# Products of probabilities and values for two groups back to back in units 8 and 2, with the second norm applied by ScalarE

## The chip, the cores and the metric

The kernel runs on one core of one Trainium2 chip. The metric is the device time of one execution in microseconds (us); the median of two runs of the kernel before is 211.42 us (211.34 to 211.49). Engines are called by the profile's names: PE (TensorE, the matmuls), PEld (its weight loads), DVE (VectorE), ACT (ScalarE), POOL (GpSimd) and SP (SyncE, here the issuer of nearly all DMAs; its queue is SPq).

## The reference

For 8 batches of 256 tokens with 128 features: a layer norm, causal cross attention with 16 heads of 8 features and a residual, then a second layer norm, a mixture of experts (2 shared, 16 routed, the best 4 of them by a softmax router) and a residual.

```
n1 = layernorm(x)
q, k, v = n1 @ Wq.T + bq, ctx @ Wk.T + bk, ctx @ Wv.T + bv     # 16 heads of 8
w = softmax(causal(q k^T / sqrt(8)));  x2 = x + (w v) @ Wo.T + bo
n2 = layernorm(x2)                                             # "the second norm"
p = softmax(n2 @ router.T);  gate = the four largest of p, zero elsewhere
out = x2 + sum_shared gelu(n2 up) down + sum_routed gate * gelu(n2 up) down
```

## The kernel before, in words

All engines are programmed by hand, each with its own in-order stream of instructions, and tied by semaphores. The attention is a software pipeline: the outer loop runs over 13 **turns**, and each turn has 12 **units** (0 to 11). In turn i a unit computes scores of batch i-1 for the row maxima (`max_unit`, L957, read by DVE at L815 and L821) and scores of batch i-2 for the exponentials (`exp_unit`, L978, read by ACT at L626 and masked by POOL at L462). Besides, each unit carries single steps of other batches: the projection of queries and keys of batch i in unit 1 (L1031, L1036), the values of batch i-1 in unit 9, and for older batches the rest of the attention and the router. A table `steps` (L297) gives each such step a lag in turns and a unit; `moved` (L305) has exceptions for batches 5 to 7 near the end, where turns from 9 on carry the chunks of the feed-forward part.

The 16 heads are 4 **groups** of 4. `pv` (L996) multiplies one group's probabilities by the values: eight instructions of 256 columns (L1006) and eight of 128 (L1009), four heads side by side in 32 columns of PE's array each. Two groups fill the bank BANK_PV; ACT copies it to `o_raw` (L601, `read_pv`). Before, the function `sums` puts the four groups of batch c in units 5, 8 and 11 of turn c+2 and in unit 1 of turn c+3, and ACT reads the bank in unit 9 and, for the second pair, in unit 1.

What follows the second read is a chain through DMAs. The row sums stand in `o_raw`; SP copies them to `den` (L408), DVE takes the reciprocal in unit 4 (step "recip", L846), SP spreads it (L415, `rden_h`), and PE, DVE and PE again form the attention output ("rden", "o"). DVE adds it to `x2` and takes its statistics (L863, L867), POOL computes the variance's power -0.5 (L499, L501), DVE applies the second norm in two instructions (step "norm2", L827), and PE transposes the result (step "xn2", L1060), which ACT reads (L648, L649).

The order of SP's queue in turn i matters here. It is fixed by L379 to L421, and every DMA in it stands behind the waits ahead of it:

```
load_ctx(i)                    # wait: values of batch i-2 computed
operands(i-1, half 1)          # six DMAs, L372
maxima(i-2, half 1)            # L377
den(i-3)   L408                # wait: second pv_read of batch i-3
num(i-3)   L410
rden_h(i-3) L415               # wait: the reciprocal of batch i-3 (den_inv)
operands(i, half 0)            # six DMAs, L372
maxima(i-1, half 0)            # L377: needed by unit 0's exp_unit of turn i+1
```

Unit 0 of the next turn waits on PE for the last two entries: `max_unit` for `op_in[0]` (L961), `exp_unit` for `m_in[0]` (L982).

Of the kernel before, what the change touches and what calls it, by code (L numbers as in the profile page):

```python
# [28 lines left out]
F32 = mybir.dt.float32  # L29
# [7 lines left out]
P = 128  # L37
# [24 lines left out]
def xattn_moe_kernel(nc, x, ctx_t, wq_t, wk_t, wv_t, wo_t, bq, bk, bv, bo, sup_t, rup_t, sdown, rdown, router_t,  # L62
# [26 lines left out]
    with ExitStack() as stack:  # L89
# [71 lines left out]
        rs2 = sb("rs2", [P, QB], F32)  # L161
        xn2 = sb("xn2", [P, QB, E], F32)
# [51 lines left out]
        stats2, rstd2, xn2_done = sem("stats2"), sem("rstd2"), sem("xn2_done")  # L214
# [46 lines left out]
        def sums(turn, t):  # L261


            c2, c3 = turn.batch(2), turn.batch(3)
            if last_scores(turn):
                steps = {1: [(c3, 3)], 3: [(c2, 0)], 4: [(c2, 1)], 6: [(c2, 2)], 7: [(c2, 3)]}
            elif isinstance(turn.at, int) and turn.at > NB + 1:
                steps = {}
            else:
                steps = {1: [(c3, 3)], 5: [(c2, 0)], 8: [(c2, 1)], 11: [(c2, 2)]}  # L270
            return [(c, g) for c, g in steps.get(t, []) if c is not None]

        def sums_read(turn, t):

            c2, c3 = turn.batch(2), turn.batch(3)
            if last_scores(turn):
                steps = {1: [(c3, 1)], 5: [(c2, 0)], 8: [(c2, 1)]}
            elif isinstance(turn.at, int) and turn.at > NB + 1:
                steps = {}
            else:  # L280
                steps = {1: [(c3, 1)], 9: [(c2, 0)]}
            return [(c, n) for c, n in steps.get(t, []) if c is not None]

        def projection(turn, t, unit):
# [13 lines left out]
            "max1": (2, 1), "qk": (0, QK_TICK), "recip": (3, 4), "rstd2": (4, 0), "norm2": (4, 1), "xn2": (4, 3), "router": (4, 5),  # L298
            "top": (4, 6), "xl": (4, 6), "exp": (4, 7), "is_top": (4, 7), "max0": (1, 8), "chosen": (4, 8), "v": (1, 9),
            "rden": (3, 9), "gate": (4, 9), "g_parts": (4, 10), "o": (3, 11), "gates": (4, 11),  # L300
# [7 lines left out]
            ("gate", 5): (9, 8), ("g_parts", 5): (9, 9),  # L308
            ("rden", 6): (9, 8), ("o", 6): (9, 9), ("rstd2", 6): (10, 0), ("norm2", 6): (10, 1), ("xn2", 6): (10, 3),
# [123 lines left out]
        def _(pool):  # L433
# [54 lines left out]
            def turn_of(turn):  # L488
                for t in range(UNITS):
# [7 lines left out]
                    if c is not None:  # L497
                        pool.wait_ge(stats2, count(4 * c + 4))
                        nc.gpsimd.tensor_scalar(var2[:, :], mv2[:, :, 1], 1e-5, None, ALU.add).then_inc(rstd2, 1)  # L499
                        pool.wait_ge(rstd2, count(2 * c + 1))  # L500
                        nc.gpsimd.tensor_tensor(rs2[:, :], var2[:, :], halfs[:, 0:QB], ALU.pow).then_inc(rstd2, 1)  # L501
                    c = due("g_parts", turn, t)
# [51 lines left out]
        def _(act):  # L554
# [65 lines left out]
            def turn_of(turn):  # L620
                for t in range(UNITS):
# [17 lines left out]
                    if t == QK_TICK + 2 and c is not None and c >= 2:  # L639
                        act.wait_ge(qk_less, 2 * c + 2)  # L640
                        nc.scalar.copy(qk2[turn.side(0)][:, 1:5:3, :], qk_res[:, :, :]).then_inc(qk_mid, 1)
                    c = due("xn2", turn, t)
# [59 lines left out]
        def _(dve):  # L702
# [97 lines left out]
            def turn_of(turn):  # L800
                for t in range(UNITS):
# [20 lines left out]
                    c = due("norm2", turn, t)  # L822
                    if c is not None:
                        dve.wait_ge(xn2t_ps, c)
                        dve.wait_ge(rstd2, count(2 * c + 2))
                        for a in range(QB):
                            nc.vector.tensor_scalar(xn2[:, a, :], x2[:, bass.ds(c * QB + a, 1), :].rearrange("p a e -> p (a e)"),  # L827
                                                    mv2[:, a, 0:1], rs2[:, a:a + 1], ALU.subtract, ALU.mult)\
                                .then_inc(xn2_done, 1)
# [24 lines left out]
                    if c is not None:  # L854
# [6 lines left out]
                        dve.wait_ge(rstd2, count(2 * c))  # L861
# [34 lines left out]
        def _(pe):  # L896
# [141 lines left out]
            def turn_of(turn):  # L1038
                for t in range(UNITS):
# [10 lines left out]
                    for c, g in sums(turn, t):  # L1050
                        pv(c, turn.side(3 if g == 3 and not (last_scores(turn) and t > 1) else 2), g)
# [159 lines left out]
```

## Time and profile before

| | |
|---|---|
| median of two runs | 211.42 us |
| the profiled execution's own time | 212.61 us |
| its span in the trace | 210.9 us |
| busy: PE, PEld, DVE, ACT, POOL | 182.4, 133.5, 168.0, 144.4, 112.3 us |
| chain that ended last, by engine | PE 59%, DVE 12%, SPq 11%, issue 7%, DMA 4%, ACT 3% |
| attention at full overlap (turns 4 to 8) | about 63 to 130 us of the span |
| feed-forward part | about 140 to 211 us |

The busy times are sums over the whole execution; a stage is read from the views by stretch. In the chain, a piece is the time by which a step pushed the end out, so pieces of matmuls there are shorter than the instructions' spans, which overlap each other. A row's "DMA" piece runs from the issue to the landing.

### The profile page before, as it was taken

Reading aid. Unit: us, or ns where it says so; the run is one execution under the profiler, and the core shown is the slowest. Engines: PE = TensorE matmul, PEld = TensorE weight load, DVE = VectorE, ACT = ScalarE, POOL = GpSimd, SP = SyncE. Lnnn points to the kernel's source line nnn. Section 1 sums busy time; section 2 is a strip of 40 time slices with the busy share of each in tenths; the row PEclk is TensorE's granted clock in tenths of the full one; section 3 lists DMA queues with packets and bytes.
Section 4 is the critical chain, followed back from the end, with each engine's and each line's share of the span. In section 5 each row is a group of like instructions: output and inputs, shape, how many; then the busy total and the mean of one; then the engine's idle time right before and its main releaser. Section 6 shows DMA issues by size and latency. Waiting matters only on the chain.

```text
span 210.9 us, 5067 instructions
## 1 busy us (share of the span) xinstructions
PE 182.4 (86%) x1546; PEld 133.5 (63%) x1546; DVE 168.0 (80%) x610; ACT 144.4 (68%) x277; POOL 112.3 (53%) x217
## 2 busy tenths in 40 slices
PE   0640796999799999999999999889999989999991
PEld 0320464666467777777777675466887867887870
DVE  5549799684778999999999997149989977778781
ACT  8373424687568878788788878877668658568651
POOL 8629851573845967759678776851593910000000
PEclk9999998899999999999999999999999999999998
DMA  3478413023233232332323210100000100010001
GB/s 74 105 210 273 112 41 92 13 75 83 60 87 95 73 102 70 81 100 65 105 73 82 78 34 3 36 2 26 8 0 0 37 15 0 3 50 0 29 21 50
DMA packets 23737, 12.99 MB, mean 62 GB/s; under 512 B 4696, under 2 KB 23400, under 8 KB 23712
## 3 DMA queue, kind: packets, MB, share of 16 engines
q1 hardware_dynamic: 23616, 12.65, 21.8%
q8 instruction: 12, 0.20, 0.4%
q14 instruction: 13, 0.11, 0.2%
q0 software_dynamic: 96, 0.03, 0.1%
HBM read 3.86 MB, written 1.05 MB: 23 GB/s over the span
## 4 chain that ended last, share of the span: by engine, by line
PE 59%; DVE 12%; SPq 11%; issue 7%; DMA 4%; ACT 3%; POOL 1%; DVEq 0%; ACTq 0%; POOLq 0%
SPq L372 6%; PE psum L1006 5%; PE psum L988 4%; PE psum L927 4%; PE psum L930 4%; PE psum L928 4%; PE psum L968 4%; DVE sb_masked L815 4%; PE psum L910 4%; PE psum L912 4%; PE psum L911 4%; PE psum L919 4%; DMA sb_x<-in_x 3%; PE psum L1009 2%; SPq L392 2%
## 5 line engine op out<-in xcount | busy, mean ns | idle before, releaser
L626 ACT ACTIVATE sb_probs<-psum 128x512 f32<-128x512 f32 x96 | 54.2, 603 | 10.4 <-PE psum L988 8.2
L462 POOL TENSOR_SCALAR_AFFINE_SELECT sb_probs<-sb_probs 128x256 f32<-128x256 f32 (+1 forms) x96 | 45.4, 491 | 18.6 <-ACT sb_probs L626 17.9
L815 DVE CUSTOM_DVE_ANT_0 sb_masked<-psum,sb_fut_w 128x256 bf16<-128x256 f32 x128 | 47.4, 417 | 3.5 <-PE psum L968 3.3
L968 PE MATMUL psum<-sb_qk_op 96*128 96x256 bf16 x128 | 26.1, 290 | 9.0 <-issue 6.4
L570 ACT ACTIVATE sb_probs<-psum 128x512 f32<-128x512 f32 x36 | 21.6, 600 | 15.8 <-PE psum L912 15.7
L712 DVE TENSOR_TENSOR sb_probs<-sb_probs,psum 128x512 f32<-128x512 f32 x32 | 21.9, 684 | 6.9 <-ACT sb_probs L570 6.9
L988 PE MATMUL psum<-sb_qk_op 128*128 128x256 bf16 x128 | 24.8, 277 | 1.4 <-ACT sb_probs L626 0.7
L821 DVE TENSOR_REDUCE sb_mx<-psum 128x4 f32<-128x512 f32 x32 | 21.6, 674 | 4.8 <-PE psum L974 4.6
L719 DVE TENSOR_TENSOR sb_hid_l<-sb_probs,sb_hid_h 128x512 fp32r<-128x512 f32 x36 | 24.7, 685 | 0.2
L576 ACT CAST sb_hid_h<-sb_probs 128x512 fp32r<-128x512 f32 x36 | 22.1, 614 | 2.0 <-DVE sb_probs L712 1.8
L1006 PE MATMUL psum<-sb_probs,sb_v_op 128*32 128x256 f32 x256 | 20.5, 391 | 1.2 <-ACT sb_o_raw L601 0.8
L968 PEld LDWEIGHTS psum<-sb_qk_op 96*128 96x128 bf16 x128 | 11.7, 105 | 13.1 <-issue 7.2
L910 PE MATMUL psum<-sb_xh,sb_up_h 128*128 128x512 f32 (+1 forms) x36 | 15.5, 431 | 0.0
L988 PEld LDWEIGHTS psum<-sb_qk_op 128*128 128x128 bf16 x128 | 11.3, 98 | 5.9 <-DMA sb_qk_op<-sb_m_t 2.1
L927 PE MATMUL psum<-sb_hid_h,sb_dn_h 128*128 128x512 f32 x36 | 14.6, 405 | 0.0
L930 PE MATMUL psum<-sb_hid_l,sb_dn_h 128*128 128x512 f32 x36 | 14.4, 401 | 0.0
L928 PE MATMUL psum<-sb_hid_h,sb_dn_l 128*128 128x512 f32 x36 | 14.3, 396 | 0.0
L912 PE MATMUL psum<-sb_xh,sb_up_l 128*128 128x512 f32 (+1 forms) x36 | 14.2, 396 | 0.0
L911 PE MATMUL psum<-sb_xl,sb_up_h 128*128 128x512 f32 (+1 forms) x36 | 14.2, 395 | 0.0
L974 PEld LDWEIGHTS psum<-sb_qk_op 96*128 96x128 bf16 x128 | 10.5, 102 | 5.6 <-issue 1.1
L1031 PE MATMUL psum<-sb_ctx,sb_wk 128*128 128x256 f32 x16 | 7.0, 530 | 8.0 <-DMA sb_ctx<-in_ctx_t 6.6
L971 PE MATMUL psum<-sb_fut_w,sb_id_b 128*128 128x512 bf16 x32 | 13.0, 405 | 1.0 <-DVE sb_mx L821 1.0
(116 smaller groups left out, 413.9 us busy)
## 6 DMA issues: line engine op xcount, KB each, us to landing
sb_qk_op<-sb_qk SPq DMA_DIRECT2D x96, 64.0 KB
sb_ctx<-in_ctx_t SPq DMA_DIRECT2D x8, 128.0 KB, 2.4
sb_num<-sb_o_raw SPq DMA_DIRECT2D x8, 128.0 KB, 2.1
out<-sb_o_raw SPq DMA_DIRECT2D x4, 256.0 KB, 2.3
sb_x<-in_x SPq DMA_DIRECT2D x3, 256.0 KB, 5.7
sb_probs<-in_rup_t SPq DMA_DIRECT2D x1, 512.0 KB, 5.8
sb_probs<-in_rdown SPq DMA_DIRECT2D x1, 512.0 KB, 6.2
sb_x<-in_x SPq DMA_DIRECT2D x2, 128.0 KB, 2.4
```

Source lines behind the costliest of these rows:

```text
L462: nc.gpsimd.affine_select(out=v, in_=v, compare_op=ALU.is_ge, fill=0.0, base=0, pattern=[[0, v.shape[1]], [1, P]], channel_multiplier=-1). ...
L626: nc.scalar.activation(probs[g][:, u * BANK:(u + 1) * BANK], psum[:, BANK_S + n % SB, :], ACT.Exp, scale=float(DH) ** -0.5).then_inc(s_exp, 1)
L719: nc.vector.tensor_tensor(hid_l[buf[k]][:, :], hid[buf[k]], hid_h[buf[k]][:, :].bitcast(F32), ALU.subtract).then_inc(hid_lo, 1)
L815: nc.vector.tensor_tensor_reduce(masked[:, 2 * (t % 4) + n, :], psum[:, BANK_M + t % MB, S * n:S * n + S], fut_w[:, :], -1.0, 3.0e38, ALU. ...
L910: mm(psum[:, k % UP_BANKS, :], up_h[:, w], xh[:, cols], start=True, stop=False)
L911: mm(psum[:, k % UP_BANKS, :], up_h[:, w], xl[:, cols], start=False, stop=False)
L927: mm(psum[:, 5, :], dn_h[:, w], hid_h[buf[k]][:, :], start=(k == 0), stop=False)
L928: mm(psum[:, 5, :], dn_l[:, w], hid_h[buf[k]][:, :], start=False, stop=False)
L930: mm(psum[:, 5, :], dn_h[:, w], hid_l[buf[k]][:, :], start=False, stop=(k == NCH - 1)).then_inc(d_ps, 1)
L968: last = mm(v[:, n, :], q_op[side][0:MROW0, h, P:2 * P], k_op[side][0:MROW0, h, :], start=True, stop=True)
L988: last = mm(bank[:, S * n:S * n + S], k_op[side][:, h, 0:P], q_op[side][:, h, :], start=True, stop=True)
L1006: mm(bank[32 * j:32 * j + 32, col:col + S], v_op[side][:, 0, J * g + j, :], probs[g][:, S * j:S * j + S], start=True, stop=False)
```

## The change

The two groups of each pair now run back to back: groups 0 and 1 in unit 8 of turn c+2, groups 2 and 3 in unit 2 of turn c+3 (in turn 9, the last with scores, in units 2, 4 and 7). The second read moves from unit 1 to unit 2. The reciprocal moves from unit 4 to unit 6, and the steps of the second norm, the transposes and the router one or two units later; the transposes of the gates move from unit 11 to unit 0 of the next turn. The second norm is applied by ACT with a scale and a bias per row, and POOL computes that bias (minus mean times reciprocal deviation) in two more instructions. SP's queue is not edited.

```diff
@@ -159,6 +159,7 @@
         mv2 = sb("mv2", [P, QB, 2], F32)
         var2 = sb("var2", [P, QB], F32)
         rs2 = sb("rs2", [P, QB], F32)
+        nmr2 = sb("nmr2", [P, QB], F32)
         xn2 = sb("xn2", [P, QB, E], F32)
         xn2_t = sb("xn2_t", [E, S], F32)
         xh = sb("xh", [E, T], F32R)
@@ -211,7 +212,7 @@
         pv_ps, pv_read = sem("pv_ps"), sem("pv_read")
         num_in, den_in, rden_in = sem("num_in"), sem("den_in"), sem("rden_in")
         den_inv, rden_ps, att_done, o_ps, x2_done = sem("den_inv"), sem("rden_ps"), sem("att_done"), sem("o_ps"), sem("x2_done")
-        stats2, rstd2, xn2_done = sem("stats2"), sem("rstd2"), sem("xn2_done")
+        stats2, rstd2, shift2, xn2_done = sem("stats2"), sem("rstd2"), sem("shift2"), sem("xn2_done")
         xn2t_ps, xn2t_read, xh_done, xl_done = sem("xn2t_ps"), sem("xn2t_read"), sem("xh_done"), sem("xl_done")
         r_ps, r_exp, r_step = sem("r_ps"), sem("r_exp"), sem("r_step")
         g_step, g_last, g_zero, pads_set, spr_zero, hrow_zero = (sem("g_step"), sem("g_last"), sem("g_zero"), sem("pads_set"),
@@ -263,22 +264,22 @@
 
             c2, c3 = turn.batch(2), turn.batch(3)
             if last_scores(turn):
-                steps = {1: [(c3, 3)], 3: [(c2, 0)], 4: [(c2, 1)], 6: [(c2, 2)], 7: [(c2, 3)]}
+                steps = {2: [(c3, 2), (c3, 3)], 4: [(c2, 0), (c2, 1)], 7: [(c2, 2), (c2, 3)]}
             elif isinstance(turn.at, int) and turn.at > NB + 1:
                 steps = {}
             else:
-                steps = {1: [(c3, 3)], 5: [(c2, 0)], 8: [(c2, 1)], 11: [(c2, 2)]}
+                steps = {2: [(c3, 2), (c3, 3)], 8: [(c2, 0), (c2, 1)]}
             return [(c, g) for c, g in steps.get(t, []) if c is not None]
 
         def sums_read(turn, t):
 
             c2, c3 = turn.batch(2), turn.batch(3)
             if last_scores(turn):
-                steps = {1: [(c3, 1)], 5: [(c2, 0)], 8: [(c2, 1)]}
+                steps = {2: [(c3, 1)], 5: [(c2, 0)], 8: [(c2, 1)]}
             elif isinstance(turn.at, int) and turn.at > NB + 1:
                 steps = {}
             else:
-                steps = {1: [(c3, 1)], 9: [(c2, 0)]}
+                steps = {2: [(c3, 1)], 9: [(c2, 0)]}
             return [(c, n) for c, n in steps.get(t, []) if c is not None]
 
         def projection(turn, t, unit):
@@ -295,9 +296,9 @@
 
 
         steps = {
-            "max1": (2, 1), "qk": (0, QK_TICK), "recip": (3, 4), "rstd2": (4, 0), "norm2": (4, 1), "xn2": (4, 3), "router": (4, 5),
-            "top": (4, 6), "xl": (4, 6), "exp": (4, 7), "is_top": (4, 7), "max0": (1, 8), "chosen": (4, 8), "v": (1, 9),
-            "rden": (3, 9), "gate": (4, 9), "g_parts": (4, 10), "o": (3, 11), "gates": (4, 11),
+            "max1": (2, 1), "qk": (0, QK_TICK), "recip": (3, 6), "rstd2": (4, 0), "norm2": (4, 2), "xn2": (4, 4), "router": (4, 6),
+            "top": (4, 7), "xl": (4, 7), "exp": (4, 8), "is_top": (4, 8), "max0": (1, 8), "chosen": (4, 9), "v": (1, 9),
+            "rden": (3, 10), "gate": (4, 10), "g_parts": (4, 11), "o": (3, 11), "gates": (5, 0),
         }
 
 
@@ -305,8 +306,8 @@
         moved = {
             ("qk", 1): (0, UNITS - 1),
             ("max1", 7): (9, 0),
-            ("gate", 5): (9, 8), ("g_parts", 5): (9, 9),
-            ("rden", 6): (9, 8), ("o", 6): (9, 9), ("rstd2", 6): (10, 0), ("norm2", 6): (10, 1), ("xn2", 6): (10, 3),
+            ("gate", 5): (9, 10), ("g_parts", 5): (9, 11), ("gates", 5): (10, 1),
+            ("recip", 6): (9, 4), ("rden", 6): (9, 8), ("o", 6): (9, 9), ("rstd2", 6): (10, 0), ("norm2", 6): (10, 1), ("xn2", 6): (10, 3),
             ("router", 6): (10, 5), ("top", 6): (10, 6), ("xl", 6): (10, 4), ("exp", 6): (10, 7), ("is_top", 6): (10, 7),
             ("chosen", 6): (11, 2), ("gate", 6): (11, 2), ("g_parts", 6): (11, 3), ("gates", 6): (11, 8),
             ("recip", 7): (10, 1), ("rden", 7): (10, 5), ("o", 7): (10, 7), ("rstd2", 7): (11, 1), ("norm2", 7): (11, 1),
@@ -498,7 +499,12 @@
                         pool.wait_ge(stats2, count(4 * c + 4))
                         nc.gpsimd.tensor_scalar(var2[:, :], mv2[:, :, 1], 1e-5, None, ALU.add).then_inc(rstd2, 1)
                         pool.wait_ge(rstd2, count(2 * c + 1))
+                        pool.wait_ge(xn2_done, QB * c)
                         nc.gpsimd.tensor_tensor(rs2[:, :], var2[:, :], halfs[:, 0:QB], ALU.pow).then_inc(rstd2, 1)
+                        nc.gpsimd.tensor_scalar(nmr2[:, :], mv2[:, :, 0], -1.0, None, ALU.mult).then_inc(shift2, 1)
+                        pool.wait_ge(shift2, 2 * c + 1)
+                        pool.wait_ge(rstd2, 2 * c + 2)
+                        nc.gpsimd.tensor_tensor(nmr2[:, :], nmr2[:, :], rs2[:, :], ALU.mult).then_inc(shift2, 1)
                     c = due("g_parts", turn, t)
                     if c is not None:
                         pool.wait_ge(r_step, count(RSTEPS * (c + 1)))
@@ -639,6 +645,14 @@
                     if t == QK_TICK + 2 and c is not None and c >= 2:
                         act.wait_ge(qk_less, 2 * c + 2)
                         nc.scalar.copy(qk2[turn.side(0)][:, 1:5:3, :], qk_res[:, :, :]).then_inc(qk_mid, 1)
+                    c = due("norm2", turn, t)
+                    if c is not None:
+                        act.wait_ge(xn2t_ps, c)
+                        act.wait_ge(x2_done, c + 1)
+                        act.wait_ge(shift2, 2 * c + 2)
+                        for a in range(QB):
+                            nc.scalar.activation(xn2[:, a, :], x2[:, c * QB + a, :], ACT.Identity, bias=nmr2[:, a:a + 1],
+                                                 scale=rs2[:, a:a + 1]).then_inc(xn2_done, 1)
                     c = due("xn2", turn, t)
                     if c is not None:
                         act.wait_ge(xl_done, c)
@@ -819,14 +833,6 @@
                             src = psum[:, BANK_M + t % MB, :].rearrange("p (j k) -> p j k", j=J)
                             dst = mx[turn.side(1)][:, 0, J * g:J * g + J]
                             nc.vector.tensor_reduce(dst, src, AX, ALU.max, negate=True).then_inc(m_max, 1)
-                    c = due("norm2", turn, t)
-                    if c is not None:
-                        dve.wait_ge(xn2t_ps, c)
-                        dve.wait_ge(rstd2, count(2 * c + 2))
-                        for a in range(QB):
-                            nc.vector.tensor_scalar(xn2[:, a, :], x2[:, bass.ds(c * QB + a, 1), :].rearrange("p a e -> p (a e)"),
-                                                    mv2[:, a, 0:1], rs2[:, a:a + 1], ALU.subtract, ALU.mult)\
-                                .then_inc(xn2_done, 1)
                     if isinstance(turn.at, int) and (turn.at, t) == (0, 9):
                         dve.wait_ge(c_in, 16 * 9)
                         nc.vector.tensor_copy(bv_all[:, :], bv_sb[:, :].to_broadcast([P, P])).then_inc(bv_spread, 1)
@@ -858,7 +864,7 @@
                         nc.vector.tensor_tensor(rows, psum[:, BANK_B, 0:QB * P].rearrange("p (a e) -> p a e", a=QB), rows,
                                                 ALU.add).then_inc(x2_done, 1)
                         dve.wait_ge(x2_done, count(c + 1))
-                        dve.wait_ge(rstd2, count(2 * c))
+                        dve.wait_ge(shift2, 2 * c)
                         for a in range(QB):
                             nc.vector.bn_stats(st2[:, a, :], x2[:, bass.ds(c * QB + a, 1), :].rearrange("p a e -> p (a e)"))\
                                 .then_inc(stats2, 1)
@@ -1048,7 +1054,7 @@
                     if c is not None:
                         transpose_maxima(c, 1)
                     for c, g in sums(turn, t):
-                        pv(c, turn.side(3 if g == 3 and not (last_scores(turn) and t > 1) else 2), g)
+                        pv(c, turn.side(turn.at - c), g)
                     p = projection(turn, t, QK_TICK)
                     if p is not None:
                         project(p)
```

## Rows read from the trace of the kernel before

**Rows 1.** Busy time of each engine in one turn, then clock, DMA share, GB/s.

```profile
91.60:105.00 13.40, 13.40 (x163) 10.12 (x160) 13.16 (x63) 11.14 (x25) 10.16 (x24) 1.00 0.32 84
```

**Rows 2.** Chain that ended last, turn 3: start us, length us, what.

```profile
53.90 2.04 DMA sb_den<-sb_o_raw
55.96 0.36 DVE sb_rden L846
56.34 0.62 SPq L415
...
61.12 2.03 DMA sb_qk_op<-sb_m_t
63.19 0.39 PE psum L988 x2
```

**Rows 3.** SP's queue in order of time, turns 4 to 6: start us, length us.

```profile
69.60 0.62 SPq L415 DMA_DIRECT2D sb_rden_h<-sb_rden  x1
...
82.95 0.62 SPq L415 DMA_DIRECT2D sb_rden_h<-sb_rden  x1
...
93.70 0.58 SPq L408 DMA_DIRECT2D sb_den<-sb_o_raw  x1
...
96.35 0.62 SPq L415 DMA_DIRECT2D sb_rden_h<-sb_rden  x1
97.06 4.00 SPq L372 DMA_DIRECT2D sb_qk_op<-sb_qk  x6
```

**Rows 4.** Chain that ended last between 60 and 121 us, columns as before.

```profile
75.57 0.64 PE psum L1090 x4
...
76.66 0.22 PE psum L988 x2
...
77.43 0.57 PE psum L1006 x8
78.00 0.22 PE psum L1009 x8
78.21 0.63 PE psum L1031 x2
78.84 0.43 PE psum L1036 x2
...
79.49 0.23 PE psum L974 x4
...
86.09 0.45 PE psum L1077 x4
...
109.61 0.54 DVE sb_mx L821
...
110.53 0.34 DVE sb_masked L815
...
119.79 0.44 PE psum L1060 x2
```

**Rows 5.** Chain between 136 and 142 us, turn 9.

```profile
139.48 0.43 PE psum L1006 x8
```

**Rows 6.** Groups by line: name, shapes, count, busy us, mean ns, idle before.

```profile
L601 ACT COPY sb_o_raw<-psum 128x512 f32<-128x512 f32 x16 | 9.3, 583 | 1.8 <-PE psum L1009 1.3
...
L827 DVE TENSOR_SCALAR sb_xn<-sb_x,sb_mv,sb_rs 128x128 f32<-128x128 f32 x16 | 5.9, 407 | 2.2 <-POOL sb_rs L501 2.2
...
L617 ACT ACTIVATE sb_qk<-psum,sb_bq 128x256 bf16<-128x256 f32 x8 | 3.8, 474 | 6.2 <-PE psum L1036 4.9 <-DMA sb_qk_op<-sb_qk 1.3
...
L648 ACT COPY sb_xn_t<-psum 128x256 f32<-128x256 f32 x8 | 2.9, 368 | 0.7 <-PE psum L1060 0.7
...
L507 POOL TENSOR_TENSOR sb_g_parts<-sb_gate,sb_g_parts 128x32 fp32r<-128x32 f32 x8 | 2.0, 254 | 0.7
...
L570 ACT ACT_TABLE_LOAD x1 | 1.3, 1283 | 0.0
```

**Rows 7.** ACT in order of time, turn 6: start us, length us, line.

```profile
91.74 0.59 ACT L601 COPY sb_o_raw<-psum 128x512 f32<-128x512 f32 x1
```

## The prediction, made before the changed kernel had run

> **What bounds the kernel now.** I read the busy time by stretch first, because a share over the whole span mixes the attention with the feed-forward part. In a turn of full overlap PE is busy for the whole 13.40 us, DVE for 13.16, ACT for 11.14 and POOL for 10.16 [rows 1]. The reader is to see that two engines are at their limit, so the step looks as if less work on PE and DVE would shorten it. That view does not hold SP's queue, so I went to the chain of waits and then to the queue itself.
>
> The chain in turn 3 does not run over PE. It goes from the copy of the row sums (issued at 53.90, in flight 2.04) over DVE's reciprocal (55.96) and the issue of `rden_h` (56.34) to the maxima (61.12, in flight 2.03) and only then to PE's unit 0, 63.19 [rows 2]. I call the end of unit 0's first score matmuls X: here 63.19 + 0.39 = 63.58. R is the moment at which `rden_h` leaves. So X comes 7.24 us after R when the queue decides. Between stand six operand DMAs, which take 4.00 us to issue, and the maxima [rows 3].
>
> From 63 us on the chain runs over PE, and X of turn 5 is 76.66 + 0.22 = 76.88 [rows 4], a turn of 13.30. Its R was 69.60 [rows 3], 7.28 earlier. The queue was thus 0.04 from deciding here too. R itself comes 69.60 - 63.58 = 6.02 after X. The queue closes a loop: from R at 82.95 it issues without a pause until the row sums leave at 93.70, 10.75 later [rows 3], and the next R follows at least 53.90 to 56.34 = 2.44 after that [rows 2]. Together 13.19. The kernel is balanced between PE (13.30) and SP's queue (13.19), and the change touches only one side by design.
>
> **What it saves on PE and DVE.** The first L1006 piece of a group takes 0.57 [rows 4]; where a second group followed at once, at the one place in turn 9, it took 0.43 [rows 5]. Four 128x128 products take 0.64 behind such a group and 0.45 elsewhere (L1090, L1077) [rows 4]. So entering costs 0.14, leaving 0.19, and two pairs per turn save 2 x 0.33 = 0.66. DVE loses the two instructions of L827, 0.41 each [rows 6]. POOL gains two small ones of about 0.25 (nearest: L507) [rows 6]; it has 3 us of room per turn, and ACT asks for their result only after the second read.
>
> **What it moves on SP's queue.** The row sums may leave only after the second read. Before, that read ended at 91.74 + 0.59 = 92.33 [rows 7], 1.37 ahead of the queue's own time, 93.70: the wait was free. Now two groups stand in unit 2. From X, PE does four steps of 0.22 (the gates' transposes, unit 1's two score steps, the transposed maxima), the projection without the leaving cost (0.63 - 0.19 + 0.43 = 0.87), unit 2's three steps (0.68) and the pair (0.57 + 0.22 + 0.43 + 0.22 = 1.44) [rows 4, 5]: 3.87. The read adds 0.59 [rows 7], so the row sums leave at X + 4.5 instead of 6.02 - (96.35 - 93.70) = X + 3.37 [rows 3]. The queue waits 1.1 us, and operands and maxima behind it wait too.
>
> The lower bound for R is then 4.5 + 2.44 = 6.94. It holds if DVE is free when the row sums land. But the reciprocal now stands behind unit 6 on DVE. ACT applies the norm after the read: I estimate 0.47 an instruction, from 0.37 for 256 columns, 0.58 for 512 and 0.47 with one pointer operand (L648, L601, L617) [rows 6], that is 128 columns at 0.26 plus two pointers at 0.11. Two make 0.94 and end at X + 5.4. PE's transposes wait for them (0.44), unit 5's maxima follow (0.45), DVE reduces them (0.54), does unit 6's two (0.68) and then the reciprocal (0.36) [rows 2, 4]: R at 7.89. If ACT were not late, PE would reach the same point 0.7 sooner, R 7.2. I take 7.65, nearer the upper end, as the order on DVE is certain and only ACT's price is estimated. Ends: 6.94 and 7.89.
>
> A turn becomes 7.65 + 7.26 = 14.91, 1.61 more than 13.30. PE alone would need less, so its saving of 0.66 disappears in the wait for `m_in[0]`. It counts four times, for the R of turns 4 to 7; later turns issue no operands there. In total +6.4 (ends +3.5 and +7.4). In turn 3 the row sums still leave by the queue's time; I take nothing, at most unit 5's and 6's work on DVE, +1.2.
>
> **The other edits.** Behind ACT's new waits stand unit 3's exponentials and the copy of the residual (L641), on which POOL's L476 and the operand DMAs depend. Those leave only 0.7 after R (97.06 against 96.35) [rows 3], so a delay of half a microsecond is covered; if R came early it would cost that. The gates' transposes in unit 0 swap places with a step of the next turn: nothing, except that the projection needs the bank free, which ACT's copy gives in time. In turn 8 the two pairs save their 0.66. Turn 9 has three pairs (-1.0) and one norm more on ACT (+0.94), which is in the chain there: nothing, between -0.7 and +0.9. Batches 6 and 7 take their norm on ACT in the feed-forward part, where PE sets the pace; nothing, at most 2 x 0.94.
>
> ScalarE's function changes there from Gelu to Identity. The trace has one table load at L570, 1.28 us, and none at L617, an Identity that stands between exponentials eight times [rows 6]; no row shows Identity between Gelus. The Trainium skill, ScalarE: Activation LUTs, "Table sets: the hidden batching unit", says cheap functions such as identity are in every set, so by it no load is added and the sum stays. The exponentials' rows agree; without it I would fear four loads (below).
>
> **Sum**: +6.4 - 0.7 = +5.7 on the profiled execution's own 212.61 us (span 210.9 and 1.7 around it), 218.3. The median of the runs is 1.2 lower, so I forecast 217.1.
>
> **Rivals.**
> - **The wait stays covered (faster).** If the row sums leave at X + 3.37 as now, PE's 12.64 is below the queue's loop of 13.19, which then sets the turn: 4 x -0.11, -0.66 in turn 8 and about -0.4 in turn 9 give -1.5, 209.9. It decides at the end of the pair: it must come by X + 2.8, and the rows give 3.87. For it speaks that PE and DVE are the busy engines, against it 1.1 us. 10%.
> - **Only the copy is late.** DVE and ACT are in time and R is at its lower bound 6.94: 14.2 per turn, 4 x 0.88 - 0.7 = +2.8, 214.2. DVE's shorter list speaks for it, the transposes behind ACT's norm against it. 18%.
> - **Table loads.** Identity between Gelus costs two loads for each of two batches, 4 x 1.28 = 5.1 on ACT on top of the forecast: 222.2. The rows at L617 speak against it. 5%.
> - **The change does not do what it says**: the second group pays its entry all the same. Then the 0.66 of turn 8 is missing, 217.8; this is inside the forecast's range and has no chance of its own.
>
> **The numbers.** The forecast has 67%: 217.1, its own range 215 to 220. The range of 8 in 10 reaches down to the second rival with its bounds (213.6) and up to the upper ends of R and of turn 3 (220.3); it leaves out the first and the third rival and a tail. Two per cent, 4.2 us, is about what a measurement of this kernel can tell from no change. Above 215.6 lie nearly all of the forecast, the table loads and a little of the second rival: 70%. Within 2%: most of the second rival, the first, and the forecast's low edge, 27%. Below 207.2 nothing has a mechanism, 3%.
>
> **What would show it.** Right: in turns 4 to 7 SP waits for L601 ahead of L408 (now never there), the reciprocal runs more than a microsecond later after X, and PE waits at unit 0 for the maxima's DMA a microsecond or so a turn; turns near 14.9; L1006 of a second group at 0.43. Wrong: SP issues the row sums without waiting, turns stay at 13.2 to 13.3, or ACT shows table loads in turns 10 and 11. What would make it wrong above all is a pair that ends sooner than X + 3.87, since every tenth counts four times.

## The result, and the profile after

The changed kernel takes 229.27 us (median of two runs, 229.23 to 229.31) against 211.42 before: a ratio of 1.0845 with a 95% interval of 1.0798 to 1.0891. That is 17.85 us slower, where 5.7 were forecast. The profiled execution has a span of 227.5 us against 210.9, so 16.6 us can be followed in the traces; the other 1.2 are those by which the profiled execution of before lay over its median.

The shares of the chain that ended last have moved away from PE, which held 59% before:

```profile
PE 38%; DVE 17%; issue 11%; SPq 11%; ACT 11%; DMA 6%; POOL 4%; ACTq 0%; DVEq 0%; POOLq 0%
```

One steady turn, from one issue of `rden_h` (R) to the next, in the view by stretch (columns as in [rows 1]) and in SP's queue (start, length, line):

```profile
102.97:118.44 15.47, 13.79 (x160) 9.88 (x160) 13.16 (x58) 11.49 (x27) 10.53 (x26) 1.00 0.28 73
```

```profile
99.59 0.58 SPq L409 DMA_DIRECT2D sb_den<-sb_o_raw  x1
...
102.97 0.62 SPq L416 DMA_DIRECT2D sb_rden_h<-sb_rden  x1
...
112.95 0.67 SPq L378 DMA_DIRECT2D sb_qk_op<-sb_m_t  x1
115.06 0.58 SPq L409 DMA_DIRECT2D sb_den<-sb_o_raw  x1
...
118.44 0.62 SPq L416 DMA_DIRECT2D sb_rden_h<-sb_rden  x1
```

A turn is 15.47 us long where it was 13.40, and PE is no longer busy for all of it. The queue now stands still from 113.62 (112.95 + 0.67) to 115.06 ahead of the row sums, a pause that the queue of [rows 3] did not have. The view of waits on SP's queue (total, times, longest) gives the two places:

```profile
SPq L416 <- DVE sb_rden L852: 17.1, 8, 4.5
SPq L409 <- ACT sb_o_raw L607: 13.9, 7, 5.3
```

The chain of one turn, cut to the pieces that matter (start, length, what):

```profile
94.27 0.41 PE psum L994 x2
...
95.30 0.27 ACT sb_gate_t L682
95.57 0.14 issue
95.70 0.67 PE psum L1037 x2
96.37 0.43 PE psum L1042 x2
...
97.47 0.57 PE psum L1012 x8
...
98.26 0.43 PE psum L1012 x8
98.69 0.26 PE psum L1015 x8
...
99.46 0.88 ACT sb_xn L654 x2
...
108.12 0.42 DVE sb_att L858
...
108.67 0.68 PE psum L1096 x4
```

X, the end of unit 0's first score matmuls, is 94.27 + 0.41 = 94.68. The pair ends at 98.95, X + 4.27, the row sums leave at 99.59, X + 4.91, and R follows at 102.97, X + 8.29. The next thing to see is that SP's queue has no piece in this chain. It goes round from PE's output product (L1096) over ACT, the projection, the pair, ACT's read and norm, and the exponentials behind them, to a DVE that then has work up to `att` (L858), and back to L1096. The queue is close all the same: the maxima leave at 92.28 and are about 2.0 us in flight in this trace, and L994 starts at 94.27.

The last steady turn of the chain does end in the queue. Its X is 109.78 + 0.36 = 110.14, and from there it runs over the pair, ACT's norm, PE's transposes of the normed rows and DVE to the reciprocal:

```profile
115.86 0.44 PE psum L1066 x2
...
118.15 0.28 DVE sb_rden L852
```

The row sums are not in it. They left at 115.06 and, by the 2.04 in flight of [rows 2], landed near 117.1 (an estimate), a microsecond before DVE came to the reciprocal.

Where the 16.6 us lie, cut at the issues of `rden_h`: up to the one at 56.34 [rows 2] (now 56.82) +0.5; the four turns after it +8.3 (53.30 became 61.62); the two after those, without operand DMAs of half 0, +2.4 (25.43 became 27.80); up to the last `rden_h` +0.5; from there to the end, mostly the feed-forward part, +5.0 (64.56 became 69.52).

The feed-forward part opens with two waits (view of waits of PE and ACT), and a stretch behind them shows PE's clock:

```profile
PE psum L1105 <- issue: 3.6, 2, 2.7
...
ACT sb_xn L654 <- POOL sb_nmr L507: 6.0, 2, 3.9
```

```profile
158.00:161.00 3.00, 3.00 (x9) 2.34 (x8) 0.04 (x1) 1.71 (x5) 1.01 (x3) 0.50 0.05 8
```

PE stands idle for the gates of batch 5, and afterwards works at the lower of its two clock levels, 1.2 GHz (granted clock 0.50), for more than the 3 us of this row. ACT's in-order stream stands before the norm of batches 6 and 7 until POOL has its bias, with the gelus behind it.

### The profile page after: what moved, and what is told of

It is laid out like the page before. It is cut to its first block, busy times and chain, and to the rows that moved or that the text cites. A ratio compares the mean times of both kernels' runs of the same rounds, so it can differ in the third digit from the quotient of the medians.

```text
span 227.5 us, 5099 instructions
## 1 busy us (share of the span) xinstructions
PE 184.7 (81%) x1546; PEld 134.0 (59%) x1546; DVE 169.3 (74%) x594; ACT 148.1 (65%) x293; POOL 115.6 (51%) x233
## 4 chain that ended last, share of the span: by engine, by line
PE 38%; DVE 17%; issue 11%; SPq 11%; ACT 11%; DMA 6%; POOL 4%; ACTq 0%; DVEq 0%; POOLq 0%
SPq L373 7%; DVE sb_masked L829 5%; PE psum L1012 4%; ACT sb_probs L632 4%; PE psum L933 3%; PE psum L936 3%; PE psum L934 3%; ACT sb_xn L654 3%; DVE sb_xn L764 3%; DMA sb_qk_op<-sb_m_t 3%; DMA sb_x<-in_x 2%; PE psum L917 2%; PE psum L918 2%; PE psum L916 2%; PE psum L994 2%
## 5 line engine op out<-in xcount | busy, mean ns | idle before, releaser
L632 ACT ACTIVATE sb_probs<-psum 128x512 f32<-128x512 f32 x96 | 55.6, 602 | 12.0 <-PE psum L994 11.1
L829 DVE CUSTOM_DVE_ANT_0 sb_masked<-psum,sb_fut_w 128x256 bf16<-128x256 f32 x128 | 48.9, 474 | 7.5 <-PE psum L974 6.7
L576 ACT ACTIVATE sb_probs<-psum 128x512 f32<-128x512 f32 x36 | 21.5, 599 | 15.3 <-PE psum L918 15.3
L994 PE MATMUL psum<-sb_qk_op 128*128 128x256 bf16 x128 | 24.8, 278 | 2.4 <-ACT sb_probs L632 1.8
L1012 PE MATMUL psum<-sb_probs,sb_v_op 128*32 128x256 f32 x256 | 20.1, 385 | 1.2 <-ACT sb_o_raw L607 1.2
L974 PEld LDWEIGHTS psum<-sb_qk_op 96*128 96x128 bf16 x128 | 11.0, 106 | 16.9 <-issue 8.1
L994 PEld LDWEIGHTS psum<-sb_qk_op 128*128 128x128 bf16 x128 | 10.8, 98 | 8.8 <-issue 2.6
L477 POOL TENSOR_TENSOR sb_qk<-sb_qk_res,sb_qk 128x512 bf16<-128x512 f32 x8 | 9.2, 1156 | 11.2 <-ACT sb_qk L647 8.5
L764 DVE TENSOR_SCALAR sb_xn<-sb_x,sb_mv,sb_rs 128x128 f32<-128x128 f32 x16 | 12.9, 981 | 2.5 <-POOL sb_rs L450 2.5
```

The source lines that it names most:

```text
L576: nc.scalar.activation(gel[buf[k]], psum[:, k % UP_BANKS, :], ACT.Gelu).then_inc(u_gelu, 1)
L632: nc.scalar.activation(probs[g][:, u * BANK:(u + 1) * BANK], psum[:, BANK_S + n % SB, :], ACT.Exp, scale=float(DH) ** -0.5).then_inc(s_exp, 1)
L829: nc.vector.tensor_tensor_reduce(masked[:, 2 * (t % 4) + n, :], psum[:, BANK_M + t % MB, S * n:S * n + S], fut_w[:, :], -1.0, 3.0e38, ALU. ...
L974: last = mm(v[:, n, :], q_op[side][0:MROW0, h, P:2 * P], k_op[side][0:MROW0, h, :], start=True, stop=True)
L994: last = mm(bank[:, S * n:S * n + S], k_op[side][:, h, 0:P], q_op[side][:, h, :], start=True, stop=True)
L1012: mm(bank[32 * j:32 * j + 32, col:col + S], v_op[side][:, 0, J * g + j, :], probs[g][:, S * j:S * j + S], start=True, stop=False)
```

## The experiments

Below, **turn** is the distance of two issues of `rden_h` in the middle of the full overlap, and **end part** the time from the end of the last read of the products to the end of the span.

| kernel | turn | end part | median | ratio to before |
|---|---|---|---|---|
| before | 13.40 | 70.1 | 211.42 | |
| after | 15.46 | 75.2 | 229.27 | 1.0845 (1.0798 to 1.0891) |
| 1: norm of batches 6, 7 on DVE | 15.50 | 72.1 | 226.35 | 1.071 (1.063 to 1.079) |
| 6: and batch 5's late steps as before | 15.52 | 70.0 | 224.00 | 1.057 (1.0465 to 1.0676) |
| 2: all norms on DVE | 14.89 | 72.4 | 223.05 | 1.0554 (1.0472 to 1.0635) |
| 3: reciprocal in unit 5 | 15.14 | 75.3 | 227.71 | 1.0774 (1.071 to 1.0838) |
| 8: half of six operand DMAs | 15.14 | 75.2 | 225.12 | 1.0623 (1.051 to 1.0736) |
| 5: before, norm on ACT | 14.05 | 73.0 | 220.12 | 1.0393 (1.0318 to 1.0467) |
| 12: same, half of six operand DMAs | 14.05 | 73.0 | 218.40 | 1.0302 (1.0232 to 1.0372) |
| 10: before, norm on ACT behind the copy | 16.87 | 70.1 | 227.65 | 1.0735 (1.068 to 1.0791) |
| 4: before, pairs in units 1 and 8 | 14.27 | 70.2 | 215.99 | 1.025 (1.0177 to 1.0323) |
| 7: same, norm on ACT for 0 to 5 | 14.80 | 69.9 | 219.68 | 1.0343 (1.0258 to 1.0427) |
| 9: before, one pair in unit 8 | 13.85 | 70.1 | 214.64 | 1.0116 (1.0063 to 1.017) |
| 11: 9 and 10 together | 16.73 | 70.0 | 224.71 | 1.0548 (1.0482 to 1.0614) |

**1. The norm of batches 6 and 7 back on DVE** (after, with the old code of L827 for these two).

```diff
+ if c is not None and c >= 6:   # DVE, as in the kernel before
- if c is not None:              # ACT
+ if c is not None and c < 6:
```

> The changed kernel, with the second norm of batches 6 and 7 alone back on DVE, in the same units. Theory A (ACT stands in order behind POOL in the feed-forward part: 3.88 and 2.10 us idle ahead of the norm, and the gelus behind it): most of the 5.1 us by which the time from the last copy of the products to the end grew comes back, 224 to 225.5 us. Rival (the later gates and POOL's own lateness move the feed-forward part whoever applies the norm): 228 to 229.5 us.

The end part falls from 75.2 to 72.1 us, the turns stay. PE's wait for the gates of batch 5 stays too, but this time the clock does not fall behind it (view by stretch and view of waits of this kernel):

```profile
158.00:161.00 3.00, 3.00 (x16) 2.42 (x15) 3.00 (x7) 2.82 (x8) 0.72 (x3) 1.00 0.05 8
```

```profile
PE psum L1113 <- issue: 3.6, 2, 2.7
```

The total, 226.35, lies between the two forecasts; 2.0 of the 5.1 are still there. It is tempting to give a part of the 3.1 us to the clock: in the trace of after the granted clock is at 0.50 from about 157.9 to 161.2, and at the full level that work would have taken some 1.7 us less. But the chain of after has no matmul there. Its last one before the gates ends at 151.66, the next stands at 178.91, and between them it runs over ACT, DVE and POOL, with the norm:

```profile
151.41 0.25 PE psum L1015 x8
...
157.86 0.73 POOL sb_rs L503
...
159.69 0.48 ACT sb_xn L654
```

Experiment 5 below has the norm on ACT without the late gates and loses 2.9 us in its end part at the full clock. So nearly all of the 3.1 is the norm; the 0.2 left was not divided further.

**6. Batch 5's late steps back in turn 9** (experiment 1, and norm, transposes, router and gates of batch 5 in their old units).

```diff
- ("gate", 5): (9, 10), ("g_parts", 5): (9, 11), ("gates", 5): (10, 1),
+ ("norm2", 5): (9, 1), ("xn2", 5): (9, 3), ("router", 5): (9, 5), ...
+ ("gate", 5): (9, 8), ("g_parts", 5): (9, 9), ("gates", 5): (9, 11),
```

> The first experiment (norm of batches 6 and 7 on DVE) with all steps of batch 5 in turn 9, from its norm to the transposes of its gates, back in the units of the kernel before. Theory A (the rest of what the feed-forward part lost, 2.0 us between last copy of the products and the end, is PE's wait for the gates of batch 5, moved to turn 10): 72.1 us falls to 70 to 70.5, the time to 223.5 to 224.8 us. Rival (the rest comes from the attention products' lateness itself): 226 us within 0.7.

PE's wait is gone, but for the 0.9 that before has as well, and the end part is 70.0, that of before:

```profile
PE psum L1114 <- issue: 0.9, 1, 0.9
```

The end part is thereby divided up: 2.1 for the gates moved late, 3.1 for the norm on ACT (2.9 where it stands alone, in experiment 5). One early turn of this run was 16.82 long, so its total is not to be compared finely.

**2. The schedule alone** (before, with the pairs and all moved units; every norm on DVE).

```diff
- steps = {1: [(c3, 3)], 5: [(c2, 0)], 8: [(c2, 1)], 11: [(c2, 2)]}
+ steps = {2: [(c3, 2), (c3, 3)], 8: [(c2, 0), (c2, 1)]}
...                           # and the pairs of turn 9, as in the change
- "recip": (3, 4), ...        # and the other steps, as in the change
+ "recip": (3, 6), ...
```

> The schedule of the changed kernel alone (pairs in units 8 and 2, later steps), with the second norm on DVE throughout and POOL's two extra instructions gone. Theory A: the schedule makes the turns long (second read late, reciprocal behind unit 6), ACT's norm only adds about half a microsecond a turn and the stalls of the feed-forward part: 219 to 222 us, turns near 14.9. Rival (the norm on ACT is the main cost, the schedule is nearly free): below 214 us.

Turns are 14.88 to 14.89, but for an early one of 16.13, and the total is a little above the expected 222. From R to X the chain runs where the forecast had put it; from X to R it runs over the projection and DVE's stream, not over the pair and the row sums:

```profile
101.13 0.62 SPq L415
...
105.90 2.02 DMA sb_qk_op<-sb_m_t
...
107.97 0.41 PE psum L988 x2
...
111.59 0.59 DVE sb_xn L827 x2
...
115.72 0.27 DVE sb_rden L846
```

```profile
113.28 0.58 SPq L408 DMA_DIRECT2D sb_den<-sb_o_raw  x1
...
116.01 0.62 SPq L415 DMA_DIRECT2D sb_rden_h<-sb_rden  x1
```

X is 107.97 + 0.41 = 108.38, which is R + 7.25; the row sums leave at X + 4.90 and the next R is X + 7.63. Queue, maxima and unit 0 close the loop. The row sums land near 115.3 (the same estimate, 113.28 + 2.04), before DVE comes to the reciprocal. What R waits for is thus the place of the reciprocal behind unit 6's maxima in DVE's stream, rather than the late row sums. The schedule alone costs 11.6 us (1.2 us lie in the early turn of the profiled execution); ACT's norm adds 0.57 a turn on top.

**3. The reciprocal one unit earlier** (after).

```diff
- ..., "recip": (3, 6), ...
+ ..., "recip": (3, 5), ...
```

> The changed kernel with the reciprocal in unit 5 instead of 6. Theory A (the loop over SP's queue sets the turns): R comes 0.7 us earlier after X, each of four turns shrinks by 0.5 to 0.7, 226.5 to 227.3 us. Rival (the turns are set by PE, ACT and DVE among themselves: the attention product in unit 10 and PE's wait for it in unit 11): no change, 229 us within 0.5.

```profile
83.87 0.58 SPq L409 DMA_DIRECT2D sb_den<-sb_o_raw  x1
...
86.56 0.62 SPq L416 DMA_DIRECT2D sb_rden_h<-sb_rden  x1
...
101.70 0.62 SPq L416 DMA_DIRECT2D sb_rden_h<-sb_rden  x1
```

From the row sums to R it is now 2.69 instead of 3.38, but the turn loses only 0.32 of the 0.69: 101.70 - 86.56 = 15.14. The total, 227.71, lies between the two forecasts. A second bound stands at 15.14.

**8. Three of the six operand DMAs of half 0 left out** (after; these operands stay as they were, so scores are computed from old data).

```diff
- for n, (a, b) in enumerate(PAIRS):
+ for n, (a, b) in enumerate(PAIRS[:3] if half == 0 else PAIRS):
```

> The changed kernel with three of the six operand DMAs of half 0 left out (so those heads lack products of the split operands): SP's queue is 2.0 us a turn shorter, and its loop would be 13.45 instead of 15.46. Theory B (a second loop, over ACT's read, its norm and exponentials, DVE's attention product and PE's output product, stands at 15.14, where the reciprocal in unit 5 already led): turns near 15.1, 227 to 228.3 us. Theory A alone (the queue sets the turns): 13.5 to 14, 220 to 224 us.

```profile
85.32 0.62 SPq L416 DMA_DIRECT2D sb_rden_h<-sb_rden  x1
86.04 2.00 SPq L373 DMA_DIRECT2D sb_qk_op<-sb_qk  x3
...
100.47 0.62 SPq L416 DMA_DIRECT2D sb_rden_h<-sb_rden  x1
```

The queue is 2.0 us shorter and the turn again 15.15. Two edits at different places of the queue's loop end at the same 15.14: the loop over PE, ACT and DVE that the chain of after shows. In both runs the chain from 84 to 117 us has no piece of SP's queue and no DMA. The queue accounts for only 0.32 of the turn above it, and the place is unit 0's wait for the maxima: from the start of L1096 to X it takes 1.46 in after (93.22 to 94.68) and 1.14 here (106.17 to 107.31). The total, 225.12, is below theory B's range, because the first of the four turns shrank more, from 15.19 to 13.70.

**5. The norm on ACT alone** (before, with the norm in its old units 1 and 3 and POOL's two instructions).

```diff
+ nc.scalar.activation(xn2[:, a, :], ..., ACT.Identity, bias=nmr2[...], scale=rs2[...])
- nc.vector.tensor_scalar(xn2[:, a, :], ..., ALU.subtract, ALU.mult)
```

> The kernel before with the second norm alone on ACT (POOL's two instructions added, every step in its old unit, groups where they were). Theory A (ACT has room in the turns, but in the feed-forward part it stands in order behind POOL, 3.1 us there between the first two runs' traces): turns stay at 13.2 to 13.4, 214 to 215.5 us. Rival (the norm on ACT costs in the turns too, as it holds up the exponentials): 217 us or more. Rival (it relieves DVE and costs nothing): 211.5 us or less.

DVE is relieved, 12.41 busy of a turn in the view by stretch, and yet the turn is 14.05. The end part is 2.9 longer than before, and the second row shows its clock, 1.00:

```profile
97.86:111.91 14.05, 13.47 (x163) 9.98 (x159) 12.41 (x59) 11.69 (x28) 10.50 (x26) 1.00 0.30 80
145.06:215.00 69.94, 65.76 (x292) 49.76 (x290) 53.41 (x115) 46.51 (x88) 17.09 (x16) 1.00 0.05 14
```

The first rival thus held: the norm on ACT costs in the turns too.

**12. The same with half of the six operand DMAs.** The chain of 5 passed through POOL's L477 and the operand DMAs, so this was to tell whether they set its turn.

```diff
- for n, (a, b) in enumerate(PAIRS):
+ for n, (a, b) in enumerate(PAIRS[:3] if half == 0 else PAIRS):
```

> The norm on ScalarE in the old units for all batches, with three of the six operand DMAs of half 0 left out, so that the maxima leave 2.0 us earlier. If the queue behind POOL's late L477 set the turn of 14.05: turns fall by 0.6 to 0.8, to 13.2 to 13.5, 216 to 217. If PE, ACT or DVE set it: turns 13.9 to 14.05, 219.5 to 220.

The turn is 14.05 still, so the queue does not set it. (The total, 218.40, is below the second forecast: at its second `rden_h` this execution is already 1.4 us ahead of that of 5.) The chain shows what does:

```profile
92.39 0.45 PE psum L1042 x2
...
93.23 0.47 ACT sb_qk L623
93.70 0.77 ACT sb_xn L654 x2
...
94.51 0.44 PE psum L1066 x2
```

ACT's norm stands in its stream behind the copies of the projection (L623). PE finishes the projection at 92.84 and cannot start the transposes of the normed rows (L1066) before 94.51. In between it has work for only a part of the time, and everything behind the transposes waits. The other pieces of this PE loop sum to 12.38, and 12.38 + 1.67 = 14.05.

**10. The norm on ACT behind the copy of the residual**, for batches 0 to 5 (transposes in unit 4).

```diff
- ..., "norm2": (4, 1), "xn2": (4, 3), ...
+ ..., "norm2": (4, 3), "xn2": (4, 4), ...
...                           # and the norm on ACT for c < 6, as in 7
```

> Kernel before with the norm of batches 0 to 5 on ScalarE, in unit 3 behind the copy of the residual (transposes of the normed rows in unit 4); batches 6 and 7 stay on DVE. Theory A (the norm on ACT cost 0.7 a turn because the copy of the residual, and with it POOL's L476 and the operand DMAs, stood behind it): turns back to 13.3 to 13.5, 211 to 213. Rival B (the exponentials behind the norm and PE's wait for the normed rows cost it, wherever the norm stands): turns 13.8 to 14.1, 215 to 217.

Neither forecast held: turns of 15.4 to 18.5. The norm is now behind DVE's residual as well, and PE waits for it in each turn, up to 1.6 us. In the stretch after one such wait the granted clock is 0.50, and the chain shows PE's pieces at nearly double length, L1020 at 1.01 (0.57 where the clock is full):

```profile
99.85:101.35 1.50, 0.00 (x1) 0.00 (x0) 1.50 (x10) 1.36 (x5) 1.50 (x3) 1.00 0.35 104
101.48:104.60 3.12, 3.12 (x27) 1.96 (x27) 0.84 (x2) 1.68 (x4) 1.61 (x4) 0.50 0.04 5
```

```profile
100.55 0.88 ACT sb_xn L654 x2
...
103.45 1.01 PE psum L1020 x8
```

Summed over half-microsecond stretches, the lower clock costs this execution up to 6.8 us within the attention (an estimate: the work done at 0.50 would have taken half as long at 1.00). The wait is of the same kind as in 5 and 12. It is dearer by itself, since the turn from 67.80 to 83.15, in which the clock stayed at 1.00, was 15.35 long, and dearer again by the clock: the next two were 18.51 and 16.87. So putting the norm behind the copy took nothing away.

**4. Pairs in units 1 and 8 alone** (before; reads, reciprocal and norm in their old places).

```diff
- steps = {1: [(c3, 3)], 5: [(c2, 0)], 8: [(c2, 1)], 11: [(c2, 2)]}
+ steps = {1: [(c3, 2), (c3, 3)], 8: [(c2, 0), (c2, 1)]}
...                           # and the pairs of turn 9, in units 1, 4 and 7
```

> The kernel before with the pairs alone moved, to units 8 and 1 (second read in unit 1 as before, all other steps and the norm as before). Theory A (what hurts is that the second read passes the time at which SP's queue would issue the row sums, X + 3.37; here it ends near X + 2.7): turns stay at 13.1 to 13.3, because the queue's loop of 13.19 takes over from PE, and two shorter turns at the end save up to 1 us: 210 to 211.4 us. Rival (two groups in one unit delay the work behind them on ACT and DVE whatever the unit): 213 us or more. Rival (PE is the only bound): 208.5 us or less.

The entry costs are saved here too, SP's queue never waits ahead of L408, and the turn is 0.87 longer: the first rival. DVE waits for the maxima's products in a place where before had 0.2 us in all (three turns; total, times, longest):

```profile
DVE sb_mx L821 <- PE psum L974: 3.1, 3, 1.0
```

While PE does two groups it produces no maxima, and DVE, with 13.1 us of work a turn, has little time to win that back. That this wait is the cause is argued and not shown: the chain of this run goes round over DVE's router steps, POOL, PE's transposed maxima (L1020), the pair and the projection back to DVE, and the next experiment speaks against DVE's load.

**7. The same with the norm on ACT for batches 0 to 5.** If DVE's load were the price of the lump, relief by two instructions a turn should have helped.

```diff
+ steps = {1: [(c3, 2), (c3, 3)], 8: [(c2, 0), (c2, 1)]}   # as in 4
+ if c is not None and c < 6:                              # norm on ACT
```

> The fourth experiment (pairs in units 1 and 8, else as before) with the second norm of batches 0 to 5 on ACT, 6 and 7 on DVE. Theory B (its turns of 14.27 are DVE's own 13.1 us of work plus the 1.15 us in which it starves while PE does a pair; with 0.7 to 0.85 us less of work the turns fall): turns near 13.5, 212.5 to 213.5 us. Rival (the chain from the gates over POOL to PE's transposes of the maxima sets them, or PE's and ACT's lumps): 215.5 to 216.5 us.

It did not: 14.80 a turn, 0.53 more than in 4, and a total above both forecasts. The two edits' losses (0.87 in 4, 0.65 in 5, 1.40 here) add up rather than offset each other.

**9. One pair alone, in unit 8** (before; groups 2 and 3 stay in units 11 and 1).

```diff
- steps = {1: [(c3, 3)], 5: [(c2, 0)], 8: [(c2, 1)], 11: [(c2, 2)]}
+ steps = {1: [(c3, 3)], 8: [(c2, 0), (c2, 1)], 11: [(c2, 2)]}
```

> Kernel before with one pair alone: groups 0 and 1 back to back in unit 8, groups 2 and 3 left in units 11 and 1, the reciprocal and the norm untouched. Theory of the balance (PE 13.30 a turn, SP's queue 13.19): PE saves 0.33 a turn, the row sums leave as before, and the queue's loop decides: turns 13.2, in all about 1 us faster, 210 to 211. Rival: a lump of two groups on PE leaves DVE, 13.1 busy of 13.3, without maxima to reduce and this is never made up: half of what two pairs cost (turns 13.7, 213 to 214).

This was the smallest form of the change and the one that might have won. It is 1.2% slower, turns of 13.85. The loss has the rival's size, about half of that of two pairs, but not its place: the wait of DVE that 4 shows does not occur here, and the chain passes from PE over DVE's maxima and residual and two copies of ACT to PE's router product, which waits.

```profile
94.25 0.46 DVE sb_mx L821
...
96.28 0.38 ACT sb_xn_t L648
...
96.70 0.62 PE psum L1067 x4
```

**11. Experiments 9 and 10 together.**

```diff
+ steps = {1: [(c3, 3)], 8: [(c2, 0), (c2, 1)], 11: [(c2, 2)]}
+ ..., "norm2": (4, 3), "xn2": (4, 4), ...
```

> The two edits of the runs before together: one pair in unit 8, the norm of batches 0 to 5 on ScalarE behind the copy of the residual. If DVE's 0.8 less work a turn gives the lump of the pair room: turns 13.2, 210 to 211, no slower than the better of the two alone. If both put PE and ACT into each other's waits: the sum of the two losses or more, 216 to 219.

Turns of 16.73, within 0.14 of 10 alone, and neither forecast held. In this kernel the longest in-order wait decides, and the pair costs nothing more beside it. No version here beats the kernel before.

## Why the prediction was right in direction and wrong in size

The direction was right, and so was a part of the mechanism: SP's queue waits ahead of L409 where it never did, the reciprocal stands behind unit 6 on DVE, R comes late, and turns grow. The size was not: the profiled execution moved by 16.6 us where 5.7 were forecast. By the forecast's own steps, the 10.9 between them are 1.9 in the four turns, 3.5 in the turns behind them, 5.0 in the feed-forward part and 0.5 at the start. Three steps failed: R was sized too early, a pair and ACT's norm were given no cost on the engines behind them, and the feed-forward part, "where PE sets the pace", was put at nothing.

- **The end of the pair**, forecast at X + 3.87, came at X + 4.27. The projection kept its price, 0.67 + 0.43: I had taken off the 0.19 for leaving the small tiles, but now it starts 0.14 later, behind a wait for ACT's copy of the gates, and a piece behind a wait is longer. The gates' transposes in unit 0, which I had costed at nothing because that copy would be "in time", were the cause of this wait. The row sums left at X + 4.91, not 4.5.
- **R** came at X + 8.29, above the upper bound of 7.89. This is the term of the loop that was mis-sized. The path is the one of the forecast's upper end, over ACT's norm, PE's transposes and DVE: the norm ends at X + 5.67 for 5.4, and the rest takes 2.62 for 2.47. I had gone below that end, to 7.65. The other end, by which the late row sums hold R, stood in no steady turn of the chains of after and experiment 2. From R to the next X it was 7.17, forecast 7.26.
- **The loop itself**: experiment 2 has R at X + 7.63 and turns of 14.89, against 7.65 and 14.91 forecast. That agreement is luck, as the forecast's 7.65 held ACT's norm, which experiment 2 leaves out, and its row sums came 0.4 later and its reciprocal 0.4 sooner than I had them. For the kernel as changed, the step that failed is that the queue alone would close the loop. Experiments 3 and 8 show a second one, over PE, ACT and DVE, at 15.14, only 0.32 below the 15.46. I had followed ACT's norm through PE's transposes to the reciprocal, and taken the exponentials behind it only for a delay of the operand DMAs that is covered. In the chain of after PE's next scores and then DVE wait for these exponentials, up to the attention product. Experiments 5 and 12 show that ACT's norm lengthens a turn also on its own, by 0.65.
- **The saving on PE** is real on the instruction and did not show in time. A second group's L1012 took 0.43 as forecast, and the forecast counted -0.7 for it in turn 8. No run with a pair in units 1, 2 or 8 had shorter steady turns than before, and experiment 9 puts one pair alone at +0.45. The two turns behind the operands grew by 2.4 (25.43 before): the same two grew by 0.6 in experiment 4 with the pairs alone, by 1.2 in 5 with the norm alone, and by 1.9 in 2 with the whole schedule and no norm on ACT. So there, too, the pairs, the norm and the moved steps each cost; how the 2.4 divides among the steps stays open.
- **The feed-forward part, costed at nothing**, is the largest miss. The steps of batch 5 that I had passed over as one or two units later put its gates behind the last unit with scores, where nothing hides them: 2.1 (experiment 6). The norm on ACT, which the forecast bounded at 1.88, the time of the instructions, is 2.9 to 3.1 (experiments 5 and 1), because the gelus stand in order behind it while it waits for POOL's bias. For 27 us PE does not set the pace there: the chain of after has no matmul between 151.66 and 178.91. The clock behind PE's idle time, which the forecast did not have, is not needed for this sum.
- **Right**: the pair of norms on ACT, forecast 0.94, is 0.88 in the chain. The rival of the table loads fell, as the rows of ACT in after show:

```profile
L654 ACT ACTIVATE sb_xn<-sb_x,sb_nmr,sb_rs 128x128 f32<-128x128 f32 x16 | 7.0, 487 | 6.0 <-POOL sb_nmr L507 6.0
...
L576 ACT ACT_TABLE_LOAD x1 | 1.3, 1283 | 0.0
```

Four of these Identities stand between gelus, and there is one load, as before. The Trainium skill, ScalarE: Activation LUTs, "Table sets: the hidden batching unit", says that cheap functions are in every set; by that rule no load was due, and this trace agrees.

- **DVE's relief** of 0.82 a turn does not show in after: its busy time in a turn is 13.16 as it was in [rows 1]. In experiment 5, with the norm alone moved, it shows (12.41). The masked maxima are not the reason, as one takes 421 ns in the turn of after and 418 in that of [rows 1] (by form). What took its place was not tried.

## What to carry to other kernels

In this kernel, whose PE, DVE and queue are all within a few per cent of the turn, a saving on one of them was worth nothing, and each new in-order wait lengthened the turn. Cost such an edit by the longest wait that it creates, followed from engine to engine until it comes back to where it began, not only to the first known loop. A step that is "one unit later" is free only while work hides it: follow it to the last iteration, where the cover ends. And when two loops lie close together, take each away in turn (a shorter queue, an earlier step): if both stop at the same number, and the chain there no longer holds the first loop, that number is the other loop.

## What the runs showed of the hardware that was not expected

The granted clock of PE fell to its lower level, 1.2 GHz, behind rather short idle times: 1.6 us of idle in a turn of experiment 10, and 2.7 us in the feed-forward part of after; each time PE then ran for 3 us and more at 0.50. It does not always fall: behind the same 2.7 us it fell in after and in experiments 3 and 8 and stayed at 1.00 in experiment 1, and of the waits of 1.6 us in experiment 10 the one that ends at 67.62 was followed by no fall. The Trainium skill, TensorE: Matmul & The Clock Gate, "What's actually happening", describes a gate with two states, slow after idle time and full after activity; the rows show both levels, 0.50 and 1.00. What a fall costs depends on the chain: in experiment 10, where PE's pieces stand in it, a turn with some 3 us at 0.50 took 16.87 and one without 15.35; in the feed-forward part of after, where no matmul stands in it, nearly all of the loss is there at the full clock too (experiment 5).
